# A graph layer on one core: order of the aggregate loads and of the last row blocks, and row pairs of x asked for beside the messages

## The edit

Only SP's order of issues changes. The first eight pairs of x (pairs 0 to 7) are asked for beside the source rows of chunks 33, 35, ..., 47 instead of after the last chunk's features; each keeps its own wait for the scatters of its chunks. Pairs 8 to 13 stay where they were. After the last messages, the seven first `agg` blocks are asked for, and then the five x blocks of `work_sb`. Pair 14 leaves that list and goes to the plan that asks for x beside the node blocks.

```diff
 X_FROM = 28
+PAIRS_FROM = X_FROM + 5
+PAIRS_BESIDE = (CHUNKS - PAIRS_FROM + 1) // 2
 XFIRST = 14
-X_AHEAD = 1
+X_AHEAD = 0
...
             for n in range(NATURAL - 1, CHUNKS):
                 next_src(n)
                 if n == X_FROM:
                     sp.wait_ge(s_zero, 16 * (ZBLOCKS + 1))
                 if X_FROM <= n < X_FROM + XEARLY:
                     load_x(n - X_FROM)
+                if n >= PAIRS_FROM and (n - PAIRS_FROM) % 2 == 0:
+                    pair = (n - PAIRS_FROM) // 2
+                    load_x_after(XEARLY + pair, pair, None)
                 if n > NATURAL:
                     load_feats(n - 1)
             load_feats(CHUNKS - 1)
...
-            for m in range(XEARLY, XEARLY + XFIRST):
+            for m in range(XEARLY + PAIRS_BESIDE, XEARLY + XFIRST):
                 load_x_after(m, m - XEARLY, None)
             sp.wait_ge(a1_ps, CHUNKS)
             sp.wait_ge(onward_sb, CHUNKS)
             sp.wait_ge(sum_ps, CHUNKS)
-            for load in x_ahead:
-                load_x_after(*load)
...
             sp.wait_ge(s_need, 1)
             low_final(0)
             for m in range(ASLOTS):
                 load_agg(m, m)
+            for load in x_ahead:
+                load_x_after(*load)
             for m in range(BLOCKS):
```

More of the change, by code:

```diff
@@ L458, in load_x @@
                 sp.dma_start(x_sb[m], block_rows(x, m)).then_inc(x_in[m % FLIGHTS], 16)
[L460 to L472, removed]
             def load_x_after(m, pair, spent):
@@ L481, in load_x_after, with load_agg @@
                 load_x(m)
-            for m in range(XEARLY, XEARLY + XFIRST):
+            sp.wait_ge(s_moved, 16)
+            for n in range(NATURAL - 1, CHUNKS):
+                next_src(n)
+                if n == X_FROM:
+                    sp.wait_ge(s_zero, 16 * (ZBLOCKS + 1))
+                if X_FROM <= n < X_FROM + XEARLY:
+                    load_x(n - X_FROM)
+                if n >= PAIRS_FROM and (n - PAIRS_FROM) % 2 == 0:
+                    pair = (n - PAIRS_FROM) // 2
+                    load_x_after(XEARLY + pair, pair, None)
+                if n > NATURAL:
+                    load_feats(n - 1)
+            load_feats(CHUNKS - 1)
+            def load_agg(m, k):
+                sp.dma_start(agg_in_sb[k], block_rows(agg, m)).then_inc(agg_in[k], 16)
+            for m in range(XEARLY + PAIRS_BESIDE, XEARLY + XFIRST):
                 load_x_after(m, m - XEARLY, None)
```

## The computation

```python
# x: (100000, 128) f32; src, dst: (25000,) int32, dst sorted; edge_attr: (25000, 20); edge_weight: (25000,)
h = maximum(layernorm(x), 0) @ W_in2f
Wij = (ssp(edge_attr @ W_f1 + b_f1) @ W_f2 + b_f2) * edge_weight[:, None]   # ssp(t) = softplus(t) - log 2
agg = segment_sum(h[src] * Wij, dst, num_segments=100000)
out = x + ssp(agg @ W_o1 + b_o1) @ W_o2 + b_o2
```

## Where the time went without the edit

| what | before |
|---|---|
| median of 3 runs (lowest to highest) | 883.19 us (879.95 to 883.42) |
| the profiled execution, time and span | 883.84 us, span 882.1 us |
| PE busy | 721.1 us, 82% |
| DVE busy | 639.9 us, 73% |
| POOL busy | 602.0 us, 68% |
| ACT busy | 520.9 us, 59% |
| DMA moved | 254.00 MB, mean 288 GB/s |

### One profiled run, no edit

One profiled execution on the slowest core, in us unless ns is written; L12 is line 12 of the kernel. 1 busy time (PEld: TensorE's weight loads), 2 busy tenths in 40 slices (PEclk: granted clock), 3 DMA queues, 4 the chain that ended last, 5 costly groups with the idle time before them and its releaser, 6 DMA issues.

```text
span 882.1 us, 17130 instructions
## 1 busy us (share of the span) xinstructions
PE 721.1 (82%) x5190; PEld 621.3 (70%) x5190; DVE 639.9 (73%) x2065; ACT 520.9 (59%) x1009; POOL 602.0 (68%) x450
## 2 busy tenths in 40 slices
PE   1375799999999999999997099639875998689885
PEld 1133688888877778778875099629775898689885
DVE  7897698778878888888675067517665687669885
ACT  2443466666666655565553077518664688679884
POOL 7877777777777677888868776777756354645530
PEclk9997899999999999999999589969999899989998
DMA  6699899997346765555685899999999999999998
GB/s 173 247 373 362 310 400 405 400 407 286 106 98 124 155 144 89 88 75 85 141 249 81 243 289 351 359 358 364 357 369 418 348 418 418 418 419 419 420 419 332
DMA packets 112628, 254.00 MB, mean 288 GB/s; under 512 B 28779, under 2 KB 58985, under 8 KB 106302
## 3 DMA queue, kind: packets, MB, share of 16 engines
q1 hardware_dynamic: 78078, 227.62, 68.4%
q0 software_dynamic: 34496, 25.72, 18.4%
HBM read 135.08 MB, written 118.20 MB: 287 GB/s over the span
## 4 chain that ended last, share of the span: by engine, by line
PE 51%; DMA 23%; DVE 9%; ACT 5%; issue 5%; POOL 4%; SPq 2%; ACTq 1%; DVEq 0%; POOLq 0%
PE bank L739 16%; DMA edge_sb<-agg 15%; PE bank L765 7%; DMA agg<-rows_io,agg_idx 6%; PE bank L777 6%; PE bank L881 5%; PE bank L789 5%; POOL agg L575 4%; DVE rows_io L1167 3%; PE ps_mask L739 3%; PE bank L722 2%; PE bank L736 2%; ACT work_sb L647 2%; PE bank L751 1%; DMA edge_sb<-in_edge_attr_dram 1%
## 5 line engine op out<-in xcount | busy, mean ns | idle before, releaser
L575 POOL DMA_INDIRECT agg<-rows_io,agg_idx x196 | 304.6, 1554 | 92.2 <-issue 46.6
L1279 DVE SCALAR_TENSOR_TENSOR act<-act,bank 128x512 f32<-128x512 f32 x196 | 134.6, 687 | 140.4 <-ACT act L698 137.5
L561 POOL DMA_INDIRECT rows_io<-in_x_dram,dst_idx x196 | 190.4, 971 | 61.3 <-issue 59.4
L693 ACT ACTIVATE act<-bank,ln 128x512 f32<-128x512 f32 x196 | 134.7, 687 | 135.1 <-PE bank L881 132.8
L881 PE MATMUL bank<-ident,edge_sb 128*128 128x128 f32 x784 | 124.0, 283 | 88.4 <-DMA edge_sb<-agg 88.1
L881 PEld LDWEIGHTS bank<-ident,edge_sb 128*128 128x128 f32 x784 | 94.5, 146 | 94.8 <-DMA edge_sb<-agg 64.5
L739 PE MATMUL bank<-wo,act 128*128 128x128 f32 x1176 | 159.9, 280 | 0.2 <-DVE act L1279 0.2
L739 PEld LDWEIGHTS bank<-wo,act 128*128 128x128 f32 x1176 | 154.4, 197 | 4.0 <-issue 0.4
L698 ACT ACTIVATE act<-act,half 128x512 f32<-128x512 f32 x196 | 139.5, 712 | 0.0
L765 PE MATMUL bank<-work_sb 128*128 128x512 f32 (+3 forms) x392 | 116.9, 441 | 0.4 <-DVE work_sb L1068 0.4
L586 POOL TENSOR_TENSOR rows_io<-rows_io,bo_rows 128x1024 f32<-128x1024 f32 x29 | 68.7, 2369 | 51.3 <-DMA rows_io<-in_x_dram 50.5
(11 more groups left out here) (175 smaller groups left out, 1184.6 us busy)
## 6 DMA issues: line engine op xcount, KB each, us to landing
agg<-clear_sb SPq DMA_DIRECT2D x49, 1024.0 KB
edge_sb<-agg SPq DMA_DIRECT2D x98, 512.0 KB, 14.4
rows_io<-in_x_dram SPq DMA_DIRECT2D x62, 512.0 KB, 14.4
out_dram<-rows_io SPq DMA_DIRECT2D x61, 512.0 KB, 14.2
edge_sb<-src_padded SPq DMA_DIRECT2D x49, 256.0 KB, 4.5
clear_sb<-in_x_dram SPq DMA_DIRECT2D x21, 512.0 KB, 10.1
out_dram<-clear_sb SPq DMA_DIRECT2D x21, 512.0 KB, 14.5
work_sb<-in_x_dram SPq DMA_DIRECT2D x12, 512.0 KB, 9.4
```

Source lines behind the costliest of these rows:

```text
L561: gp.indirect_dma_start(rows_io[:, t * D : (t + 1) * D], None, x[:, :], bass.IndirectOffsetOnAxis(dst_idx[:, t : t + 1], 0)).then_inc(gath ...
L575: gp.indirect_dma_start(agg[:, :], bass.IndirectOffsetOnAxis(agg_idx[:, t : t + 1], 0), rows_io[:, t * D : (t + 1) * D], None, compute_op= ...
L693: act.activation(act2[u % RING][:, :], ps_z2[u % RING][:, :], ACT.Exp, bias=ln2[:, :]).then_inc(exp2, 1)
L1279: dve.scalar_tensor_tensor(act2[k][:, :], act2[k][:, :], LOG_CAP, ps_z2[k][:, :], ALU.min, ALU.max).then_inc(act2_sb, 1)
```

## Forecast, written ahead of the run

Between the last messages and first node block, SP's order was taken to bound the kernel. PE's earlier start counted only as DMA room filled in 476 to 500 us: 883.2 minus 8 to 9, about 874.5 us, range 867 to 881.5.

## Timing with the edit

About level: a run takes 0.38% less time than it did.

| | before | after |
|---|---|---|
| median of 20 runs (lowest to highest) | 882.41 us (879.85 to 886.54) | 878.27 us (876.86 to 884.48) |
| ratio after to before, 95% interval | | 0.9962 (0.9951 to 0.9973) |
| the profiled execution, time and span | 883.84 us, span 882.1 us | 884.48 us, span 882.7 us |

The change takes 4.1 us off, 0.4%. The forecast was 874.5 us, a gain of 8.7 us by the median then known; the time lies inside the range of 867 to 881.5 us, but the gain is less than half of the one forecast. By its interval the change is faster by 0.27 to 0.49%, so it fell into the class "within 0.5%", to which the forecast gave a chance of 0.22, and not into "faster by over 0.5%" with 0.7.

A forecast was written before the change was run, and what follows sets the result against it.

The forecast's parts named there:

- The wait in SP's order: Between last messages and first node block: SP stands until 499.2 us for pair 14; first `agg` blocks could go 17.9 us earlier.
- The hold-up of the scatters: Beside the messages: eight early x blocks cost about 10 us of scatter time, half returning; chunk 28 about 4 us later.
- PE's start 13 us earlier: At the first node block: PE, idle 27.46 us until 507.3 us, starts its node matmuls about 13 us earlier.
- the last term, the 8 us of DMA room: In 476 to 500 us: DMA share 0.69 against 1.05 leaves room, 24 us times 0.36 of 1.05, a gain of 8 us.
- the gain behind 500 us: From 500 us, at the node blocks: DMA engines saturated at a share of 1.05, node-block bytes unchanged, so no gain counted there.
- The messages did not slow: At PE's messages, beside the early x loads: they shouldn't slow, as they use little of the DMA.

## Review

### Why the prediction missed: the empty room in the DMA was counted as filled

The main cause of the measured 4.1 us: the new order of SP's issues (no wait for pair 14, and the `agg` blocks first) gains about twice that, and the eight x blocks beside the messages hold up the scatters and give half of it back. With the new order alone the kernel takes 874.5 us against 883.0, 8.5 us less (4.8 to 8.9 by the ratio); with the pairs beside the messages alone it takes 886.3 us, 3.3 us more (1.9 to 4.9 by the ratio); the whole change takes 878.3 us against 882.4.

**The wait in SP's order was read rightly.** The forecast said that SP stood for pair 14, which needs 30 scattered chunks, while the `agg` blocks needed only 28. With only that pair taken from between, the first `agg` blocks went out at 486.0 us instead of 500.6, and the kernel took 877.3 us.

**The hold-up of the scatters was foreseen, a little too large.** The forecast was 10 us at the loads, half of it given back, chunk 28 about 4 us later, and PE's start 13 us earlier. Measured in a second profile of the changed kernel, whose execution was nearer to the median (span 876.9 us): POOL's last scatters before 440 us run 8.1 us behind (the 88th is issued at 436.7 us instead of 428.6), and 5.2 us of this are back at the 112th, the last of chunk 28 (481.8 instead of 478.9). There six loads follow in a burst instead of 14. PE starts at 492.9 us, 14.4 us earlier. POOL's idle time before scatters in 300 to 440 us that ended when an earlier scatter had landed shows it (us in all, times). First the kernel with the new order alone, then the changed kernel (second profile):

```profile
  DMA agg<-rows_io,agg_idx: 8.0, 7
```

```profile
  DMA agg<-rows_io,agg_idx: 18.8, 13
```

POOL issues a scatter only when the one three before it has landed (four before it from chunk 28 on), so one that lands late makes it stand. The scatters come from POOL and the loads from SP, and the loads still delay the scatters. The Trainium skill, "DMA: Bandwidth & Descriptors", section "Issuing engines are not separate DMA queues", says that DMAs of all issuing engines run on the same 16 engines and interleave. The trace is in line with it: these 10.8 us more of standing for a scatter that had not landed (18.8 against 8.0) appear beside loads that another engine issued, at a DMA share of only 0.66. The run with eight extra loads, thrown away, but with the later burst left as it was, made the first `agg` block 12.5 us later and the kernel about 10 us slower than the new order alone (on another chip, each beside the kernel before). There the stretch from 440 to 476 us was as full as without the extra loads (181 against 190 GB/s). So it is the hold-up that costs, and no lack of bytes in that stretch.

**The step that failed is the last term, the 8 us of DMA room.** The forecast took the room that the DMA engines had in 476 to 500 us (a share of 0.69, where 1.05 was thought to be full) as filled in full. In the changed kernel that share rose to 0.77 only: 204 instead of 162 GB/s over 24 us are 1.0 MB more, which is 2.4 us at the 419 GB/s of the later blocks, and not 8 us. The first half of that room got emptier, first before, then after (second profile):

```profile
476.00:488.00 12.00, 3.26 (x25) 2.85 (x23) 4.10 (x17) 1.25 (x3) 10.06 (x7) 0.75 0.63 153
```

```profile
476.00:488.00 12.00, 4.78 (x28) 3.63 (x28) 5.34 (x24) 1.25 (x3) 10.02 (x7) 0.88 0.48 75
```

Before, the five `work_sb` blocks went out at 482.7 us. After, they stand behind the `agg` blocks, which wait for chunk 28, held up by the early pairs, until 486.7 us. The forecast's own numbers gave that time (482.7 us and 4 us of delay), but the delay was taken off PE's start and not off the room. With the new order alone the stretch carries 250 GB/s, 2.1 MB or 5.0 us more than before, so the hold-up cost 1.1 MB or 2.6 us of it.

**The forecast also put the gain behind 500 us at nothing, as it called the DMA saturated there at a share of 1.05, and that was wrong.** That share was a mean: in the kernel before it was 1.00 at 296 GB/s in 500 to 525 us and 1.10 at 341 GB/s in 525 to 550 us. With the changed kernel the 55 us from 500 to 555 us went from 322 GB/s to 358, 2.0 MB or 4.7 us; with the new order alone to 359. That the forecast's 8 us come close to the 8.5 us of the new order alone is luck: there 5.0 us lie in the room that was counted, and as much again in the stretch that was left out.

**The pairs beside the messages moved no more bytes by 476 us.** Up to 476 us the kernel before, the one with the new order alone and the changed one (second profile) have all moved 21.5 MB since 300 us. The eight loads only went from a half-empty stretch (440 to 476 us: 92 GB/s instead of 192) into another (300 to 440 us: 130 instead of 104), and nothing else was asked for in the room that they left. What remains of them is the delay of the scatters.

**What the end goes with is bytes moved early.** The rates of the four windows from 300 to 555 us times their lengths give the MB moved; the kernel before has 43.1, from 162 GB/s in 476 to 500 us, 322 GB/s in 500 to 555 us, and these two windows of it (the last three columns are the granted PE clock, the DMA share and GB/s):

```profile
300.00:440.00 140.00, 137.25 (x931) 110.50 (x931) 113.97 (x516) 80.56 (x189) 111.70 (x73) 1.00 0.62 104
440.00:476.00 36.00, 35.12 (x237) 28.01 (x236) 24.25 (x105) 19.68 (x46) 25.57 (x17) 1.00 0.76 192
```

| kernel | MB by 555 us | against before | at 419 GB/s | span against 882.1 us |
|---|---|---|---|---|
| new order alone | 47.3 | +4.2 | -10.0 us | -9.7 us |
| only pair 14 taken out | 46.8 | +3.7 | -8.8 us | -6.6 us |
| whole change (second profile) | 46.1 | +3.0 | -7.2 us | -5.2 us |
| whole change (first profile) | 44.5 | +1.4 | -3.4 us | +0.6 us |
| eight extra loads, without their 4.2 MB | 42.7 | -0.3 | +0.8 us | +3.8 us |
| pairs beside the messages alone | 42.6 | -0.5 | +1.2 us | +2.1 us |

The first three and the last sort as their times do, with sizes within 2.2 us. The other two miss by 4.0 and 3.0 us, so the bytes are an account that goes with the end and not a proof of what sets it; no run changed them alone. PE's start doesn't sort even the first three: with only pair 14 taken out PE starts later than in the changed kernel (496.4 against 492.9 us) and the kernel still ends earlier. What makes up the rest of each row was not tried. The scatters' own share of the DMA, which these bytes hardly count, may be a part: with the eight extra loads the last scatter is issued at 662.7 us, against 650.7 in the kernel before. In the changed kernel (second profile) it is issued at 651.5 us, which leaves its 2 us open.

**The messages did not slow**, as forecast: with the pairs alone beside them PE's last message matmuls start at 478.05 us, against 478.32 before. In the two profiles of the whole change they start 1.5 and 3.4 us later than before, but both of these executions are 1.1 and 3.0 us behind already at 136 us, where no changed load has run.

### What to carry to other kernels

Before a load is moved into a stretch where the DMA engines look half empty, ask what small, latency-bound transfers live there: here eight loads of 512 KB beside indirect scatters with three under way made the kernel slower by themselves, although the engines had room. A change made of two moves should be priced as two sums on the same resource; here one was worth 7 to 8.5 us and the other cost 3 to 5 us. Room in a resource counts only from the moment at which something may be asked for: a delay must be taken off that room too, and not only off the start of an engine. And a busy share over a long window is a mean, so look at shorter windows before calling a stretch full. A queue that takes its waits in order should not hold a wait for late data ahead of loads that are ready.

### What the runs showed of the hardware

The mean DMA share of the page goes above 1 and is no fixed mark of fullness: over windows of 25 us or more the most that was seen is 1.11 at 352 to 361 GB/s with scatters beside the block transfers, and 1.03 at 418 to 419 GB/s without them. A mean of 1.05 at 322 GB/s over 55 us hid a first part at 1.00 and 296 GB/s. A 512 KB load beside the scatters added 1.0 us of scatter time on the average (8.1 us for eight, at the 88th scatter) in the second profile of the changed kernel, and 1.9 us (15.3 us for eight) where the same slots were loaded twice. That run was on another chip and its profiled execution 2.2 us above its median; why its loads were dearer stays open.
